# A fused attention and FFN kernel: the first batch's k and v come from unscaled columns of x, and VectorE, GpSimd and the state matmuls take a new order

**Profiler page.** One profiled execution on the slowest core, in us unless ns is written; L12 is line 12 of the kernel. 1 busy time (PEld: TensorE's weight loads), 2 busy tenths in 40 slices (PEclk: granted clock), 3 DMA queues, 4 the chain that ended last, 5 costly groups with the idle time before them and its releaser, 6 DMA issues.

```text
span 554.7 us, 11599 instructions
## 1 busy us (share of the span) xinstructions
PE 535.8 (97%) x3580; PEld 403.4 (73%) x3580; DVE 453.3 (82%) x966; ACT 455.2 (82%) x941; POOL 203.7 (37%) x280
## 2 busy tenths in 40 slices
PE   7869999999999999999999999999999999999995
PEld 4545878768787786868777686877867687786774
DVE  5886869789797888978798897978889787988674
ACT  4776898888889888888978888897888889787774
POOL 3856434243353414435341533534144353310001
PEclk9999999999999999999999999999999999999999
DMA  8202100211112021211202111120211110010001
GB/s 275 78 23 58 57 20 2 65 33 39 58 38 57 2 57 35 38 57 38 57 0 55 39 38 57 38 56 0 54 41 38 57 38 19 1 37 2 6 16 39
DMA packets 28406, 23.82 MB, mean 43 GB/s; under 512 B 3552, under 2 KB 21472, under 8 KB 28384
## 3 DMA queue, kind: packets, MB, share of 16 engines
q1 hardware_dynamic: 28096, 23.43, 15.3%
q10 hardware_dynamic: 288, 0.10, 0.1%
HBM read 19.31 MB, written 4.22 MB: 42 GB/s over the span
## 4 chain that ended last, share of the span: by engine, by line
PE 91%; DVE 3%; ACT 2%; POOL 2%; issue 1%; DVEq 0%; POOLq 0%; ACTq 0%
PE fps L523 29%; PE fps L526 28%; PE ring L459 6%; PE ring L489 5%; PE ring L437 5%; PE ring L408 4%; PE ring L498 3%; PE ring L506 3%; PE ring L416 2%; PE fps L568 1%; PE fps L514 1%; PE ring L446 1%; PE fps L723 1%; PE ring L469 1%; DVE h L1111 1%
## 5 line engine op out<-in xcount | busy, mean ns | idle before, releaser
L523 PE MATMUL fps<-hid_hi,w_hi 128*128 128x512 f32 (+1 forms) x584 | 231.1, 397 | 0.2 <-DVE hid_lo L1125 0.2
L526 PE MATMUL fps<-hid_lo,w_hi 128*128 128x512 f32 (+1 forms) x584 | 227.3, 390 | 0.9 <-DVE hid_lo L1125 0.5
L523 PEld LDWEIGHTS fps<-hid_hi,w_hi 128*128 128x128 f32 x584 | 109.8, 188 | 27.1 <-issue 3.4
L860 ACT ACTIVATE hid_hi<-fps,col 128x512 fp32r<-128x512 f32 x127 | 89.6, 706 | 46.4 <-PE fps L526 46.3
L526 PEld LDWEIGHTS fps<-hid_lo,w_hi 128*128 128x128 f32 x584 | 109.8, 188 | 23.1 <-DVE hid_lo L1125 0.9
L1125 DVE TENSOR_TENSOR hid_lo<-fps,hid_hi 128x512 fp32r<-128x512 f32 x127 | 85.8, 685 | 18.7 <-ACT fps L862 18.1
L1111 DVE SCALAR_TENSOR_TENSOR h<-fps,col,gate_zo 128x512 f32<-128x512 f32 x64 | 47.7, 745 | 49.0 <-ACT gate_zo L847 41.7
L862 ACT ACTIVATE fps<-fps,col 128x512 f32<-128x512 f32 x127 | 85.9, 677 | 0.0
L807 ACT ACTIVATE phiT<-ring 128x512 f32<-128x512 f32 x127 | 77.2, 636 | 2.9 <-PE ring L437 1.6
L303 DVE TENSOR_TENSOR phi_k<-phi_k 128x896 f32<-128x896 f32 x64 | 68.0, 1085 | 0.2 <-ACT v_one L790 0.2
L1117 DVE TENSOR_TENSOR hid_lo<-h,hid_hi 128x512 fp32r<-128x512 f32 x64 | 53.5, 836 | 10.1 <-ACT hid_hi L852 8.5
(11 more groups left out here) (141 smaller groups left out, 923.5 us busy)
## 6 DMA issues: line engine op xcount, KB each, us to landing
x_res<-in_x SPq DMA_DIRECT2D x16, 256.0 KB, 3.9
x_nrm<-in_x SPq DMA_DIRECT2D x15, 256.0 KB, 2.7
out<-gate_zo SPq DMA_DIRECT2D x15, 256.0 KB, 2.4
x_cols<-in_xT SPq DMA_DIRECT2D x14, 256.0 KB, 2.6
rn_row<-rn_rows SPq DMA_DIRECT2D x14, 256.0 KB, 4.4
w_raw<-in_h SPq DMA_DIRECT2D x2, 1024.0 KB, 9.8
w_raw<-in_w SPq DMA_DIRECT2D x3, 256.0 KB, 4.0
sel_raw<-in_sel SPq DMA_DIRECT2D x1, 320.0 KB, 5.8
```

The costliest lines, as they stand in the source:

```text
L523: nc.tensor.matmul(out, w[:, o:o + P], hi, start=start, stop=False)
L526: return nc.tensor.matmul(out, w[:, o:o + P], lo, start=False, stop=stop)
L860: nc.scalar.activation(hid[1 - layer][0][:, m, :], fps[:, bank, :], ACT.Gelu, scale=scale)\
```

**Timings so far.**

| what | value |
|---|---|
| median of 3 runs | 557.44 us (557.33 to 558.88) |
| profiled execution: its time, and its span | 556.76 us, 554.7 us |
| busy share of the span | PE 97%, DVE 82%, ACT 82%, POOL 37% |
| PE busy in 0-10, 10-20, 20-30, 30-40 us | 7.26, 7.67, 9.82, 5.47 us |
| PE busy in 40-60, 60-80 us | 18.40, 20.00 us |
| granted TensorE clock, 0 to 80 us | 1.00 in each stretch |
| chain that ended last, by engine | PE 91%, DVE 3%, ACT 2%, POOL 2% |

**Task.**

```python
def reference(x, gamma, w_q, w_kv, w_out, w1, s1, w2, s2, h1, t1, h2, t2, w3, s3):   # x: 16 x 512 x 128
    n = sqrt(sum(x * x, -1)); normed = gamma * x / max(n, 1e-12) * sqrt(128)
    q, (k, v) = heads(normed @ w_q) / 4, heads(normed @ w_kv)        # 8 heads of 16
    q, k = [1, q, q(x)q / sqrt 2], [1, k, k(x)k / sqrt 2]            # 1 + 16 + 256 features
    state, k_sum = einsum('bhnd,bhne->bhde', k, v), sum(k, tokens)
    out = einsum('bhnd,bhde->bhne', q, state) / max(q . k_sum, 1e-5)
    x = layernorm(x + out @ w_out)
    h = silu(x @ w1.T * s1) * (x @ w2.T * s2)                        # 512 wide
    h = gelu(h @ h1.T * t1); h = gelu(h @ h2.T * t2)
    return layernorm(x + h @ w3.T * s3)
```

**Change tried.** In step 0 a load of the columns of x is added behind those of the k, v and q weights. ScalarE and VectorE split these columns into `x1T`, TensorE projects k and v from them (three tiles into banks of `fps`), and ScalarE's copies multiply by the norm `rn`. q still goes by the scaled and transposed x. The first batch's x is loaded in the token order of `x_res`, so that its high and low parts are written without a rearrangement. ScalarE makes `w_qkv_hi` in VectorE's place. Three filler matmuls (`keep_busy`) go or change. In batch 1, GpSimd does both `k_small` ahead of `inv_std`, and the state is accumulated tile by tile, two tiles of it ahead of the first FFN layer. In every step the state's matmuls have the tile as the outer loop, and VectorE does `gelu_tile` between the `phi_k_main` calls.

```diff
-            sp.dma_start(x_nrm[:, :, :], x_d[0]).then_inc(nrm_loaded, 16)
+            sp.dma_start(x_nrm[:, :, :], x_res_d[0]).then_inc(nrm_loaded, 16)
             sp.dma_start(w_qkv_raw[:, 0:2 * P], w_kv).then_inc(qkv_w_loaded, 16)
             sp.dma_start(w_qkv_raw[:, 2 * P:], w_q).then_inc(qkv_w_loaded, 16)
+            sp.dma_start(x_cols[:, :], xT[0]).then_inc(raw_cols_loaded, 16)
...
-                if is_step(t, 0):
-                    keep_busy(256)
-                    keep_busy(256)
...
                 elif j == 0:
-                    pe.wait_ge(ring_free[bank_of(RING, "xT")], read(RING, t, "xT"))
-                    if is_step(t, 0):
-                        pe.wait_ge(qkv_w_ready, 7)
+                    pe.wait_ge(raw_hi_ready, 1)
+                    pe.wait_ge(raw_lo_ready, 1)
+                    pe.wait_ge(qkv_w_ready, 7)
...
+                x_hi, x_lo = x1T if is_step(t, 0) else (xnT_hi, xnT_lo)
...
-            def state(t):
+            def state(t, tiles=range(NT)):
...
-                for g in range(2):
-                    for j in range(NT):
...
+                for j in tiles:
...
+                    for g in range(2):
...
                         rest_of_q(1, 1)
+                        state(1, (0,))
                         pe.wait_ge(front_free, 2)
                         transpose_x1(1, 0)
                         sums_of_q(1, 5)
-                        keep_busy(256, 3)
+                        state(1, (1,))
...
                         sums_of_q(1, 6)
-                        state(1)
+                        state(1, (2, 3))
                         sums_of_q(1, 7)
...
# ScalarE: copy_kv, sel after copy_kv(0, 2), ahead of step 0
+                    act.wait_ge(rn_ready, 1)
+                    scale = rn[:, j:j + 1]
...
+            act.wait_ge(raw_cols_loaded, 16)
+            nc.scalar.activation(x1T[0][:, :], x_cols[:, :], ACT.Copy).then_inc(raw_hi_ready, 1)
...
+            act.wait_ge(qkv_w_ready, 5)
+            nc.scalar.activation(w_qkv_hi[:, :], w_qkv[:, :], ACT.Copy).then_inc(qkv_w_ready, 1)
...
# VectorE, every step
                 if front:
                     phi_k_main(t, 0)
-                    phi_k_main(t, 1)
...
+                if front:
+                    phi_k_main(t, 1)
+                if ffn:
+                    gelu_tile(t, 1, 1)
+                if front:
                     phi_k_main(t, 2)
                 if ffn:
-                    gelu_tile(t, 1, 1)
+                    gelu_tile(t, 1, 2)
                 if front:
                     phi_k_main(t, 3)
...
# VectorE, steps 0 and 1
                 x_lo(0)
-                most_low_bits(0)
                 phi_k_main(0, 0)
                 phi_k_main(0, 1)
                 q_lo(0, 0, 1)
+                most_low_bits(0)
...
                 phi_k_main(1, 0)
+                sum_squares(2)
                 norm_scale(0, x1p, mv, rstd, mv_ready, rstd_ready, x1[0], x1_ready)
-                sum_squares(2)
...
-            nc.vector.tensor_copy(w_qkv_hi[:, :], w_qkv[:, :]).then_inc(qkv_w_ready, 1)
+            dve.wait_ge(raw_hi_ready, 1)
+            nc.vector.tensor_tensor(x1T[1][:, :], x_cols[:, :], x1T[0][:, :].bitcast(F32), ALU.subtract)\
+                .then_inc(raw_lo_ready, 1)
...
# GpSimd, batch 1
             k_small(1, 0)
+            k_small(1, 1)
             inv_std(0, veps_ready, veps, rstd, rstd_ready)
             pool.wait_ge(x1_ready, 1)
             norm_of_x(2)
-            k_small(1, 1)
```

More of the change, by code:

```diff
@@ L56 @@
 FIRST_ONLY = {"xT": 2}
-ELSEWHERE = {(1, "kv2"), (1, "kv3"), (1, "qT")}
+ELSEWHERE = {(0, "kv0"), (0, "kv1"), (0, "kv2"), (1, "kv2"), (1, "kv3"), (1, "qT")}
 def is_positive(count):
@@ L204, in build @@
         w_hi_ready = [sem(f"w_hi_ready{part}") for part in range(4)]
+        raw_cols_loaded, raw_hi_ready, raw_lo_ready = sem("raw_cols_loaded"), sem("raw_hi_ready"), sem("raw_lo_ready")
+        raw_kv_full, raw_kv_free = sem("raw_kv_full"), sem("raw_kv_free")
         front_full, front_free, q_front_ready = sem("front_full"), sem("front_free"), sem("q_front_ready")
@@ L263, in x_tiles @@
         def x_tiles(t, tile):
-            return tile[:, :] if t == 1 else tile[:, :].rearrange("c (p j) -> c j p", j=NT)
+            return tile[:, :]
         def ring_tiles(t):
             bank = ring[:, bank_of(RING, "xT"), :]
-            return bank if t == 1 else bank.rearrange("c (j p) -> c j p", j=NT)
+            return bank
         FRONT_BANK = {"kv2": 1, "kv3": 2, "qT": 3}
+        RAW_BANK = {"kv0": 1, "kv1": 2, "kv2": 3}
         def front_bank(t, what):
+            if is_step(t, 0) and what in RAW_BANK:
+                return fps[:, RAW_BANK[what], :]
             return fps[:, FRONT_BANK[what], :] if is_step(t, 1) and what in FRONT_BANK else ring[:, bank_of(RING, what), :]
@@ L280, in wait_kv @@
                 eng.wait_ge(front_free, j - 1)
+            elif is_step(t, 0) and j < 3:
+                eng.wait_ge(raw_kv_free, j + 1)
             else:
@@ L327, in load_cols @@
                     sp.wait_ge(x_scaled_ready, n - 2)
+                else:
+                    sp.wait_ge(raw_lo_ready, 1)
                 sp.dma_start(x_cols[:, :], xT[bass.ds(n, 1)].rearrange("b d n -> (b d) n")).then_inc(cols_loaded, 16)
@@ L400, in project_kv @@
                     pe.wait_ge(x_lo_ready, t - 1)
+                elif j == 0 and is_step(t, 1):
+                    pe.wait_ge(ring_free[bank_of(RING, "xT")], read(RING, t, "xT"))
+                    pe.wait_ge(raw_kv_free, 3)
                 elif j == 0:
-                    pe.wait_ge(ring_free[bank_of(RING, "xT")], read(RING, t, "xT"))
-                    if is_step(t, 0):
-                        pe.wait_ge(qkv_w_ready, 7)
-                if not (is_step(t, 1) and j >= 2):
+                    pe.wait_ge(raw_hi_ready, 1)
+                    pe.wait_ge(raw_lo_ready, 1)
+                    pe.wait_ge(qkv_w_ready, 7)
+                if not (is_step(t, 1) and j >= 2 or is_step(t, 0) and j < 3):
                     bank_wait(RING, ring_free, t, f"kv{j}")
-                for n, (x_part, w_part) in enumerate(((xnT_hi, w_qkv_hi), (xnT_hi, w_qkv_lo), (xnT_lo, w_qkv_hi))):
+                x_hi, x_lo = x1T if is_step(t, 0) else (xnT_hi, xnT_lo)
+                for n, (x_part, w_part) in enumerate(((x_hi, w_qkv_hi), (x_hi, w_qkv_lo), (x_lo, w_qkv_hi))):
                     mm = nc.tensor.matmul(front_bank(t, f"kv{j}")[:, 0:KV], x_part[:, j * P:(j + 1) * P],
                                           w_part[:, 0:KV], start=(n == 0), stop=(n == 2))
-                mm.then_inc(front_full if is_step(t, 1) and j >= 2 else ring_full, 1)
+                if is_step(t, 0) and j < 3:
+                    mm.then_inc(raw_kv_full, 1)
+                else:
+                    mm.then_inc(front_full if is_step(t, 1) and j >= 2 else ring_full, 1)
             def project_q(t):
+                if is_step(t, 0):
+                    pe.wait_ge(ring_free[bank_of(RING, "xT")], read(RING, t, "xT"))
                 if not is_step(t, 1):
@@ L438, in sums_of_q @@
                                  start=True, stop=True).then_inc(ring_full, 1)
-                if is_step(t, 0) and 2 <= f < 7 or is_step(t, 1) and 2 <= f < 5:
+                if is_step(t, 0) and 2 <= f < 7:
+                    keep_busy(P, 0, w_qkv)
+                if is_step(t, 1) and 2 <= f < 5:
                     keep_busy(P)
@@ L447, in rest_of_q @@
                                  start=True, stop=True).then_inc(ring_full, 1)
-            def state(t):
+            def state(t, tiles=range(NT)):
                 bank = bank_of(RING, "state")
-                bank_wait(RING, ring_free, t, "state")
-                for g in range(2):
-                    for j in range(NT):
-                        if g == 0:
-                            pe.wait_ge(phi_k_ready, NT * t + j + 1)
-                            pe.wait_ge(k_small_ready, 2 * t + j // 2 + 1)
+                for j in tiles:
+                    if j == 0:
+                        bank_wait(RING, ring_free, t, "state")
+                    pe.wait_ge(phi_k_ready, NT * t + j + 1)
+                    pe.wait_ge(k_small_ready, 2 * t + j // 2 + 1)
+                    for g in range(2):
                         for hh in range(4):
@@ L462, in state @@
                                                   skip_group_check=True)
-                mm.then_inc(ring_full, 1)
+                if NT - 1 in tiles:
+                    mm.then_inc(ring_full, 1)
             def transpose_state(t):
@@ L659, in step @@
                     if is_step(t, 0):
-                        keep_busy(N)
+                        keep_busy(3 * P, 0, w_qkv)
                     if ffn:
@@ L783, in copy_kv @@
                 v = bank[:, P:KV].rearrange("p (h e) -> p h e", e=VS)
+                scale, free = 1.0, ring_free[bank_of(RING, f"kv{j}")]
                 if is_step(t, 1) and j >= 2:
```

(23 more changed lines are left out.)

**Forecast.** The prediction took TensorE to bound the kernel, never waiting from 60 us on, so all gain lay in the first 50 us. Step 0's 1.4 plus step 1's 2.0 made 3.4 us, giving 553.9 us, range 552.4 to 555.6.

**Effect.** Run time stayed within half a per cent, down by 0.28%.

The changed kernel took 556.33 us (median of 8 runs, 555.17 to 556.71) against 557.38 us of the kernel before in the same comparison (median of 8). The ratio is 0.9972 with a 95% interval of 0.996 to 0.9984: faster by 0.28%, or 1.05 us, where 3.4 us had been forecast. The profiled execution took 556.71 us, its span is 554.5 us.

What follows compares the result with a forecast made beforehand.

Steps and rivals of the forecast that it cites:

- The clock should stay at full speed: TensorE's clock over the whole run: no fall to the lower level was expected, and no time was counted for one.
- Step 0, "1.4 us stay": First k and v matmul from unscaled columns: start about 8.2 instead of 10.63 us, worth 2.4, about 1.0 given back.
- The loss of 1.0 us through the slower first load: Step 0: first x load in x_res order lands in 3.9 instead of 2.7 us, delaying squares and VectorE's weight chain.
- Step 1, "2.0 us stay": Batch 1: earlier k_small and 32 matmuls behind the first FFN layer save 2.3 us; inv_std perhaps 0.3 us later.
- nothing to gain there: From 60 us on: TensorE never waits, longest wait 0.2 us up to 520 us, so the new order gains nothing.
- The danger that the forecast priced at 5.6 us: Some 14 full steps: last phi_k tiles behind a gelu tile delay state matmuls 0.4 us each, giving 559.5 us.

**Why the prediction was wrong.**

The forecast was 553.9 us, a gain of 3.4 us; measured were 556.33 us, 1.05 us less than before. The step that failed: its sum let every matmul start when its data were ready, and held nothing for the place where TensorE's code lies, which cost 2.9 us. It also put the steady part at nothing, which gave back 1.0 us (by the traces 1.5 us).

**The main cause: TensorE ran out of instructions behind a branch.** The changed kernel has 13 instructions fewer ahead of its taken branch, which begins at instruction 4036 in place of 4049. In the trace TensorE then stops for 2.33 us after two matmuls of batch 1's output projection, with the matmuls' input ready and no semaphore to wait for. With four filler matmuls in the branch that is *not* taken, which only push the taken one 16 instructions on, the changed kernel took 553.41 us in place of 556.33. With 61 such fillers, which put the kernel *before* in the bad place, it took 560.44 us in place of 557.40. So the place of the code cost 2.9 to 3.0 us, most of the 3.4 us that the forecast had counted on. The gap itself is 2.3 to 2.5 us. The rest goes to the work behind it, which then runs at the half clock: from the first matmul of the output projection to its end it takes 4.6 us in the kernel before with the 61 fillers (34.42 + 1.65 - 31.45) and 1.1 us without them.

Where it stops points to a block of instructions that was not there yet. The changed kernel lacks instruction 4043 of TensorE's program first, the kernel before with the 61 fillers lacks 4299, exactly 256 further on; both are at 203 modulo 256. The branch begins 7 and 6 instructions ahead of that place in these two (at 196 and 197), and behind it in the two without a gap (209 and 212). The Trainium skill, page "Runtime: NRT & Kernel Launch", section "Instruction fetch mechanics", says that the sequencer refills its instruction memory in blocks of 16 KiB, 256 instructions, and that a taken branch out of the resident window forces a fetch before execution goes on. By that rule the four kernels agree: a branch target a few instructions ahead of a block's end needs the next block at once, one just past the end has a whole block to run. The page calls the crossing of a block "mostly hidden"; the crossing right behind a taken branch was not, it cost 2.33 and 2.51 us. The fetch itself is not shown: one 16 KB packet of an instruction queue falls in the changed kernel's gap, at 31.9 us, but packets come at 32.0 and 32.3 us in the kernel before too, where nothing waits, and no view tells whose instructions a packet holds.

**"The clock should stay at full speed" was wrong in the traces, but is the smaller part.** The changed kernel's profile has the half clock from about 16.3 to 19.6 us and from 33.7 to 40.2 us. The second fall went away with the gap. The first comes behind 2.6 us of idle TensorE, as q's sums now wait for ScalarE, and is gone with three more filler matmuls in that place; the padded kernel then took 553.28 us against 553.41 without them. The Trainium skill, page "TensorE: Matmul & The Clock Gate", Part 1, describes the lower clock as the state of an idle array, which activity releases; the runs agree, 0.57 becoming 1.00 when PE's busy time ahead rose from 1.38 to 3.32 of 4 us. The profile of before that the forecast read, with a mean clock of 0.999, was an unusual one: twelve later runs of the same kernel have 0.989 to 0.995, the eight of the changed kernel 0.987 to 0.993. A fall of the clock in the start needs no change: in the kernel before with only VectorE's new order the clock is at 0.50 from 38 to 40 us, behind 2.4 us of idle TensorE, where the profile of before has the same idle stretch and stays at 1.00. It cost that run nothing up to its first full step (mark at 84.11 against 84.09 us).

**Step 0, "1.4 us stay": right at its first link, gone by the last.** The first k and v matmul came 1.51 us earlier (9.12 against 10.63 us). But q's first sum came only 0.92 us earlier (14.78 against 15.70) and the first state matmul 0.29 us (19.77 against 20.06). ScalarE's three copies of a tile take 0.38, 0.30 and 0.38 us with the norm as their scale in place of 0.29, 0.21 and 0.30, and the copy of `sel` now stands ahead of q's. With the clock kept up by fillers the first state matmul came 0.8 us earlier (19.27 against 20.06). The forecast priced the start of a chain and did not follow it to the state. The loss of 1.0 us through the slower first load came out by luck: it was read from median landing times over all steps, and the square of x starts only 0.50 us later (4.02 against 3.52). But the split weights are ready 1.05 us later (8.98 against 7.93), as VectorE's split of the columns, 1.55 us long, now stands ahead of them.

**Step 1, "2.0 us stay": right up to the state, less behind it.** From the first matmul of the first FFN layer to the next FFN matmul behind the state it took 6.72 us before (47.29 - 40.57) and 4.60 us after (48.18 - 43.58), 2.1 us less. With the four fillers and no gap it is 4.60 us too (45.28 - 40.68). Some 0.7 us of it is given back there, where TensorE then waits for GpSimd's scaled columns of batch 2, a path that the change does not shorten. At the first transpose of y the trace of that run is 1.2 us ahead of the kernel before (82.89 against 84.09).

**The steady part, "nothing to gain there", was wrong.** The forecast read the view of waits, whose longest entry was 0.2 us in 460 us. But it asked for the matmuls' waits alone. In every second step a weight load waited for the gelu tile that frees a bank, and the matmul behind it is drawn as 0.50 us in place of 0.39; the view of the weight loads' waits has 2.2 us of this, six times. VectorE's new order alone, put into the kernel before, took 556.43 us in place of 557.40, and made all steps 32.3 to 32.4 us. The danger that the forecast priced at 5.6 us, that the later products of k hold the state up in every step, did not come: the steps became shorter.

The account, by medians: 557.40 before; VectorE's order -1.0; the rest of the change -3.0 (556.43 to 553.41); the place of the code +2.9; 556.33 after. The -3.0 is what is left over, no run has it alone, and the traces show less of it: 1.2 us at the first mark, where the profile of before is of its fastest execution and that of the padded kernel of its slowest. So how much the first steps gained is open between these figures. That the padded kernel's 553.41 us lies near the forecast of 553.9 is in part luck: the steady part gave 1.0 us or more that had not been counted, and of step 0's 1.4 us little is seen.

**What to carry to other kernels.**

When a kernel has a branch on an engine, look at the first work behind it after every edit of the code in front of it. Idle time under "issue" with the inputs ready can be missing code; a few instructions of padding in code that never runs test it, and may end it. Before calling a steady part fixed, take the distance of one mark per step over several steps: uneven steps show a wait that the list of the matmuls' waits does not, and the weight loads' list may. Follow a gain at the head of a chain to the operation that the next stage waits for, and judge a small change by several runs.

**What the runs showed that was not expected.**

- Fillers in a branch that is never taken moved the time by 0.5% either way: 2.9 us less on one kernel, 3.0 us more on the other.
- In step 0 of the changed kernel two of VectorE's products of k (from 15.77 us on) take 2.95 us in all, and GpSimd's last part of `k_small` beside them (from 16.18 us on) 1.59 us; before they took 2.12 and 0.74 us. The two now run at the same time. This was seen, not tested by itself.
- TensorE stopped at instruction 4043 in one program and at 4299 in the other, exactly 256 apart, though the two branches begin 257 apart.
